# Attention, experts, state-space mixer and channel mix on one core: router steps reordered and tap sums moved between stages

**Profiler page.** The page is one execution under the profiler, slowest core; times in us unless marked ns, Lnnn a source line. Parts: engine busy times, 40 slices in busy tenths (PEclk is TensorE's granted clock), DMA queues, the critical chain, the costliest instruction groups (busy, mean ns, idle before and its releaser), DMA issues. The chain is left out here.

```text
span 2090.0 us, 31211 instructions
## 1 busy us (share of the span) xinstructions
PE 1741.2 (83%) x11293; PEld 1329.0 (64%) x11293; DVE 1389.6 (66%) x3309; ACT 876.3 (42%) x1573; POOL 831.9 (40%) x870
## 2 busy tenths in 40 slices
PE   7878999799979996884347999999999730997998
PEld 4456776577757775663236877777887500885776
DVE  4556896688767886772887787878531157457774
ACT  1222443244324441441645564646576343115553
POOL 1210454225522453255001545454588566004544
PEclk8868998799989997995568999999999965998999
DMA  4000011101111111022422657566667460541111
GB/s 144 20 23 20 22 62 35 61 11 53 53 40 34 33 43 33 23 65 75 124 39 59 173 148 181 147 172 154 181 173 183 90 193 22 162 142 36 42 50 61
DMA packets 237636, 176.68 MB, mean 85 GB/s; under 512 B 81212, under 2 KB 231716, under 8 KB 237356
## 3 DMA queue, kind: packets, MB, share of 16 engines
q1 hardware_dynamic: 208968, 145.00, 23.6%
q0 software_dynamic: 18432, 27.54, 6.2%
q10 hardware_dynamic: 10084, 2.15, 0.5%
HBM read 133.39 MB, written 41.26 MB: 84 GB/s over the span
## 5 line engine op out<-in xcount | busy, mean ns | idle before, releaser
L1403 PE MATMUL ps<-late,w 128*128 128x256 f32 x1536 | 360.4, 385 | 2.9 <-ACT late L1571 2.9
L1403 PEld LDWEIGHTS ps<-late,w 128*128 128x128 f32 x1536 | 285.1, 192 | 39.5 <-ACT late L1571 5.3
L1298 POOL DMA_INDIRECT acc<-late,token_index x96 | 166.7, 1736 | 232.5 <-DVE late L1738 206.9
L579 POOL TENSOR_TENSOR numerators<-numerators,eps_kv_sum 128x272 f32<-128x272 f32 x64 | 48.7, 761 | 416.2 <-DVE numerators L1011 415.6
L1571 ACT ACTIVATE late<-ps,b_columns 128x256 f32<-128x256 f32 x384 | 158.7, 471 | 123.5 <-PE ps L1403 122.9
L1289 POOL DMA_INDIRECT gathered<-hrow,token_index x96 | 100.7, 1049 | 123.1 <-DMA token_index<-idx_dram 94.5
L949 DVE TENSOR_REDUCE key_max<-ps 128x8 f32<-128x512 f32 x128 | 82.3, 684 | 92.8 <-PE ps L700 92.6
L1738 DVE TENSOR_SCALAR late<-ps,gathered,inverse_sums 128x256 f32<-128x256 f32 x96 | 47.7, 538 | 133.0 <-PE ps L1427 128.4
L766 PEld LDWEIGHTS ps<-kv_blocks,query_featuresT 128*128 128x128 f32 x1024 | 122.9, 197 | 1.2 <-issue 1.0
L766 PE MATMUL ps<-kv_blocks,query_featuresT 128*128 128x34 f32 x1024 | 123.3, 277 | 0.0
L861 ACT ACTIVATE query_featuresT<-ps 128x512 f32<-128x512 f32 x128 | 75.4, 589 | 79.1 <-PE ps L756 79.1
(11 more groups left out here) (333 smaller groups left out, 4203.0 us busy)
## 6 DMA issues: line engine op xcount, KB each, us to landing
w<-in_L_ffn_W_dram SPq DMA_DIRECT2D x48, 1024.0 KB, 6.2
toeplitz_reversed<-kernel_dram SPq DMA_DIRECT2D x32, 512.0 KB, 3.9
w<-in_L_ffn_W_dram SPq DMA_DIRECT2D x48, 256.0 KB, 7.0
x_tiles<-in_L_attn_query_dram SPq DMA_DIRECT2D x16, 512.0 KB, 4.2
x_again<-in_L_attn_query_dram SPq DMA_DIRECT2D x16, 512.0 KB, 4.0
acc<-x_again SPq DMA_DIRECT2D x16, 512.0 KB, 2.9
hrow<-expert_in SPq DMA_DIRECT2D x16, 512.0 KB, 2.9
x_all<-acc SPq DMA_DIRECT2D x16, 512.0 KB, 8.3
```

The lines of the kernel that those rows point to most:

```text
L1298: pool.indirect_dma_start(out=acc, out_offset=bass.IndirectOffsetOnAxis(idx[:, e // EG % 2, e % EG, t:t + 1], 0), in_=y[:, e % 3, t, :], i ...
L1403: m = pe.matmul(ps[HID[n % 3]][:, j % 2 * CAP:(j % 2 + 1) * CAP], w1[:, e % NW, j // 2 * KH + k, j % 2 * P:j % 2 * P + P], xgT[:, e % 2, k ...
```

**Starting point.**

- median of 3 runs: 2103.74 us (2103.74 to 2106.94)
- profiled execution, its own time: 2091.82 us
- span of the profile: 2090.0 us
- PE busy: 1741.2 us (83%)
- DVE busy: 1389.6 us (66%)
- ACT busy: 876.3 us (42%)
- POOL busy: 831.9 us (40%)
- mean granted TensorE clock: 0.889

**Task.**

```python
h = _layernorm(x) * (1 + cb) + sb          # after linear attention, layer 0
x = x + gb * _L0_ffn_ref(h, ...)

def _L0_ffn_ref(x, Wr, W1, b1, W2, b2):    # E = 48 experts, cap = 256 tokens each
    xf = x.reshape(-1, D)
    logits = xf @ Wr.T
    vals, idx = jax.lax.top_k(logits.T, cap)
    w = jax.nn.softmax(vals, axis=-1)
    xg = xf[idx]
    h = gelu(einsum('ecd,esdm->ecsm', xg, W1) + b1[:, None])
    y = einsum('ecsm,esmk->ecsk', h, W2) + b2[:, None]
    y = y.reshape(E, cap, D) * w[..., None]
    return jnp.zeros_like(xf).at[idx.reshape(-1)].add(y.reshape(-1, D))

def _ssm_forward(x, A_log, B, C, D):       # layer 1, on layernorm(x) * (1 + ca) + sa
    P = exp(t[:, None, None] * A_log[None])
    K = einsum('lsm,sm->lm', P, C.T * B) * sign[:, None]   # the filter's taps
    return causal_depthwise_conv(x, K) + x * D
```

**Change tried.** The last group's router steps no longer wait in the order for the whole of the preceding group's: when that group's part 5 is out, the last group's parts and the rest of the preceding group's alternate. The last store of `x_again` is issued ahead of the last logits. In the last expert TensorE makes the transposes of expert 45 after two of the eight pieces and the outputs of expert 46 after five, and the transposes of expert 46 at its end. The 16 tap steps move from the mixer to the end of the experts, three ahead of the last expert's transposes and thirteen behind them, with three banks instead of two; the taps are kept in the buffers of `w1` and `gathered` and stored in two transfers by SyncE, and the mixer's waits go by a semaphore that both stages share.

```diff
@@ -178,8 +178,13 @@
                 next(side, None)
                 yield
             if t - 3 >= b * TB and (t - 3) % G == G - 1:
-                run(side)
-                side = steps("router", (t - 3) // G, 8)
+                if (t - 3) // G == NG - 1:
+                    while ("router", 5, NG - 2) not in order:
+                        next(side)
+                    unfinished.append(steps("router", NG - 1, 8))
+                else:
+                    run(side)
+                    side = steps("router", (t - 3) // G, 8)
         unfinished.append(side)
 
     def key_groups(b):
@@ -627,11 +632,11 @@
                 elif (name, part) == ("router", 6):
                     sp.wait_ge(h2_mod, i + 1)
                     sp.dma_start(hrow_t[:, i * G:i * G + G, 0:D], h2[:, :, :]).then_inc(st_h2, 16)
+                    if i == NG - 1:
+                        first_sums(i)
                 elif (name, part) == ("router", 7):
                     sp.wait_ge(lg_ready, i + 1)
                     sp.dma_start(logits_dram[:, i * 512:i * 512 + 512], lg[:, :]).then_inc(st_lg, 16)
-                    if i == NG - 1:
-                        first_sums(i)
                     if i % BG == BG - 1 and i // BG + 2 < B:
                         expert_rows(i // BG + 2)
 
@@ -1151,6 +1156,7 @@
         ld_w1, ld_w2, gathered, scattered = sems("ld_w1_", NW), sems("ld_w2_", NW), sems("gathered", NX), sems("scattered", 2)
         ld_b2, ld_b1, ld_idx, st_idx, ld_conv, ld_logits = (
             sem("ld_b2"), sem("ld_b1"), sem("ld_idx"), sem("st_idx"), sem("ld_conv"), sems("ld_logits", NGROUP))
+        taps_summed, taps_copied = sem("taps_summed"), sem("taps_copied")
         st_zeros, st_weights = sem("st_tap_zeros"), sem("st_weights")
         tables_made = sem("tables_made")
         pool_made, b1_turned, b1_ready = sem("expert_masks"), sem("b1_turned"), sem("b1_ready")
@@ -1196,6 +1202,15 @@
             if 4 <= part < 4 + CONV_Q:
                 return "octet", part - 4
             return None, None
+
+        def new_taps(channels):
+
+            inside = channels.start < IN_W1
+            rows, at = (w1[0:4], channels.start) if inside else (xg[0:4], channels.start - IN_W1)
+            return view(rows, [P, channels.stop - channels.start], [1, P], at=at * P)
+
+        TAP_STEPS = MC // 4
+        IN_W1 = NW * SK * M // P
 
         def search(e):
 
@@ -1274,7 +1289,7 @@
                     pool.tensor_scalar(tile_power[:, chs], pw[:, :, 0], 1.0, None, ALU.mult).then_inc(step.sem, 1)
                     pool.wait_ge(step.sem, step.up())
                     pool.tensor_tensor(pw[:, :, 0::2], pw[:, :, 0::2], view(b4[:, chs], [1, CH], [0, P // 2 + 1]), ALU.mult)
-                    pool.tensor_tensor(pw[:, :, 1::2], pw[:, :, 1::2], view(minus_b4[:, chs], [1, CH], [0, P // 2]), ALU.mult)
+                    pool.tensor_tensor(pw[:, :, 1::2], pw[:, :, 1::2], view(minus_b4[:, chs], [1, CH], [0, P // 2]), ALU.mult).then_inc(signed_powers, 1)
                 kind, q = conv_part(e)
                 if kind == "octet":
                     chs = chs_of(q)
@@ -1336,6 +1351,10 @@
             for e in range(NW, EX):
                 sp.wait_ge(out_mm, e - NW + 1)
                 weights(e)
+            taps_dram = kernel_dram.rearrange("(g m) n -> g m n", g=4)
+            for part in (slice(0, IN_W1), slice(IN_W1, MC)):
+                sp.wait_ge(taps_copied, part.stop // 4)
+                sp.dma_start(taps_dram[:, part, 0:P], new_taps(part)).then_inc(c.taps_stored, 16)
             sp.wait_ge(st_zeros, 16)
             for e in (EX - 2, EX - 1):
                 sp.wait_ge(scattered[e % 2], scatters(e))
@@ -1426,6 +1445,20 @@
                     for k in range(KH):
                         m = pe.transpose(ps[BACK][:, t * D + k * P:t * D + k * P + P], yT[:, e % 2, k, t * P:t * P + P], c.ident[:, :])
                 m.then_inc(y_turned, 1)
+
+            def taps_step(n):
+
+                bank = ps[HID[n % 3]]
+                if n >= 3:
+                    pe.wait_ge(taps_copied, n - 2)
+                elif n == 0:
+                    pe.wait_ge(h_ready, 4 * EX)
+                    pe.wait_ge(signed_powers, CONV_Q)
+                    pe.wait_ge(ld_conv, 16 * 14)
+                    pe.wait_ge(conv_made, 1)
+                pe.matmul(bank[0:4, :], quarter[:, :], outof[:, 4 * n:4 * n + 4, 1:P + 1], start=True, stop=False, skip_group_check=True)
+                pe.matmul(bank[0:4, P - 1::P], c.ident[0:4, 0:4], d4[:, 4 * n:4 * n + 4], start=False, stop=True,
+                          skip_group_check=True).then_inc(taps_summed, 1)
 
             def search_step(e, n):
                 g = search(e)
@@ -1480,10 +1513,23 @@
                             search_step(e, 3 * (e % EG) + j // 4)
                         if j == 4 and e // EG + 1 < NGROUP and 1 <= e % EG <= 4:
                             compact(e // EG + 1, 2 * (e % EG) - 1)
-                if e >= 2:
+                        if e == EX - 1 and j == 1:
+                            turn_back(e - 2)
+                        if e == EX - 1 and j == 4:
+                            output(e - 1)
+                if e == EX - 1:
+                    turn_back(e - 1)
+                    continue
+                if e >= 2 and e != EX:
                     turn_back(e - 2)
                 if 1 <= e <= EX:
                     output(e - 1)
+                if e == EX:
+                    for n in range(3):
+                        taps_step(n)
+                elif e == EX + 1:
+                    for n in range(3, TAP_STEPS):
+                        taps_step(n)
                 if e < EX:
                     search_step(e, 3 * (e % EG) + 2)
                 if e // EG + 1 < NGROUP and e % EG < 4:
@@ -1579,6 +1625,12 @@
                 if e % EG == 4 and e // EG + 1 < NGROUP:
                     send_index(e // EG + 1)
                 conv_steps(e)
+            for n in range(TAP_STEPS):
+                act.wait_ge(taps_summed, n + 1)
+                if 4 * n == IN_W1:
+                    act.wait_ge(y_ready, EX)
+                act.activation(new_taps(slice(4 * n, 4 * n + 4)), ps[HID[n % 3]][0:4, :].rearrange("g (m l) -> g m l", m=4),
+                               ACT.Copy).then_inc(taps_copied, 1)
 
         def dve_program():
             step = c.dve_step
@@ -1866,7 +1918,6 @@
         gated, aggr, rows_kept, shifts, normal, half_scaled, h3_part = (
             sem(n) for n in ("gated", "mix_aggr", "mix_rows_kept", "mix_shifts", "mix_normal", "half_scaled", "h3_part"))
         h3_done, cleared = sem("h3_done"), sem("banks_cleared")
-        taps_summed, taps_copied, st_taps = sem("taps_summed"), sem("taps_copied"), sem("st_taps")
         states_mm, scanned, state_ready, conv_mm, conv_out, conv_turned, conv_added = (
             sem(n) for n in ("states_mm", "scanned", "state_ready", "conv_mm", "conv_out", "conv_turned", "conv_added"))
 
@@ -1881,9 +1932,7 @@
             NU = NT // U
             st_, mv, rs = tb("mix_stats", [P, U, 6]), tb("mix_mean_var", [P, 2, U, 2]), tb("mix_rstd", [P, 2, 3, U])
             minus_half = tb("mix_minus_half", [P, U])
-            new_taps = view(h3[0:4, :, :], [P, MC], [1, P])
             ROWS = 2
-            TAPS = (6, 7)
 
             def bank_row(b, kind):
 
@@ -1899,25 +1948,6 @@
                         sp.dma_start(ca_row[:, b, :], everyone(mod1[b, CA, :])).then_inc(ld_scale[b], 16)
                         sp.dma_start(sa_row[:, b, :], everyone(mod1[b, SA, :])).then_inc(ld_scale[b], 16)
                 sp.wait_ge(h3_done, 1)
-
-            def pe_taps():
-
-                for n in range(2 * NQ):
-                    bank = ps[TAPS[n % 2]]
-                    if n >= 2:
-                        pe.wait_ge(taps_copied, n - 1)
-                    pe.matmul(bank[0:4, :], conv["quarter"][:, :], conv["outof"][:, 4 * n:4 * n + 4, 1:P + 1], start=True, stop=False,
-                              skip_group_check=True)
-                    pe.matmul(bank[0:4, P - 1::P], c.ident[0:4, 0:4], conv["d_by_quarter"][:, 4 * n:4 * n + 4], start=False, stop=True,
-                              skip_group_check=True).then_inc(taps_summed, 1)
-
-            def act_taps():
-                for n in range(2 * NQ):
-                    act.wait_ge(taps_summed, n + 1)
-                    act.activation(new_taps[:, 4 * n:4 * n + 4, :], ps[TAPS[n % 2]][0:4, :].rearrange("g (m l) -> g m l", m=4),
-                                   ACT.Copy).then_inc(taps_copied, 1)
-                act.wait_ge(taps_copied, 2 * NQ)
-                act.dma_start(kernel_dram.rearrange("(g m) n -> g m n", g=4)[:, :, 0:P], new_taps).then_inc(st_taps, 16)
 
             def pool_norm():
                 pool.memset(minus_half[:, :], -0.5).then_inc(c.pool_step.sem, 1)
@@ -1967,7 +1997,7 @@
 
                 def shift(g):
                     if g == 0:
-                        dve.wait_ge(st_taps, 16)
```

(6 more changed lines are left out.)

**Forecast.** The prediction took the kernel as a chain of stages with barriers, bound by each stage's last engine to arrive; -6.8 + 4.4 - 1.5 = -3.9 us from 2103.74 us gave 2099.8 us, range 2095.0 to 2105.0.

**Effect.** The edit hardly moved the run time (-0.49%).

| | before | after |
|---|---|---|
| median | 2103.72 us (20 runs) | 2091.4 us (20 runs) |
| ratio, 95% interval | | 0.9951, 0.9935 to 0.9966 |
| span of the profiled execution | 2090.0 us | 2088.5 us |
| mean granted TensorE clock | 0.889 | 0.886 |

The kernel became faster by 0.49%, some 10.3 us (2103.72 x 0.0049), with 7.2 to 13.7 us in the interval. The spans of the two profiled executions differ by only 1.5 us: in the one of after, all work up to the last addition to `x_again` ended at 963.77 us, in the one of before at 957.82 us.

A forecast was written before the change was run, and what follows sets the result against it.

The forecast's parts named there:

- the experts' tail: End of the experts: taps' store ends the stage, SyncE pays 4.7 us at the barrier again, next stage later: +4.4 us.
- estimate of where SyncE arrives: End of the experts: TensorE ends near 1675.0, last copy and store's issue take 1.2 us, so SyncE arrives at 1676.2.
- The router: End of attention: last group's statistics no longer wait for the preceding group's logits, the whole chain moves forward: -6.8 us.
- The mixer's start: Start of the mixer: of the first shift's 3.1 us wait for stored taps about 1.5 us comes back: -1.5 us.
- The way to a slower kernel: Experts' tail: clock falls in gaps, tap products take 1.86 us, thirteen steps last about 11 us longer; near 2111 us.

**Why the prediction was wrong.**

The main cause of the measured 0.49% (interval 0.34% to 0.65%) is the order of the last group's router steps, with the earlier last store of `x_again`. With these two edits alone, the kernel's ratio to the one before was 0.996 (0.9936 to 0.9984), and the stretch from the last addition of attention to the experts' first load fell from 27.91 to 20.07 us in its trace and in that of the whole change. With the two taken back out of the changed kernel, that stretch was 27.93 us again and the ratio 0.9982, with an interval (0.9961 to 1.0004) that includes 1. The prediction was 2099.8 us, a gain of 3.9 us, and the time of 2091.4 us lies below its range of 2095.0 to 2105.0. By the traces the gain is 8.9 us (summed below), and of the 5.0 us between the two the first step below makes 4.3.

- **The step that failed: the experts' tail.** The tail is the stretch from the last expert's first product to the mixer's first load. The prediction put the last taps' store at the end of the stage and then added 4.7 us, because SyncE had waited that long at the barrier; that made +4.4 us. Measured, the tail went from 32.03 to 32.14 us: +0.1 us. The 4.7 us were no price of the barrier. GpSimd's drain, the instruction with which it enters the barrier, began at 1666.9 among the last expert's scatters and ran for 8.96 us, to 1675.9, and SyncE, there at 1671.8, waited for it; the row of the wait names TensorE as releaser, which had drained at 1659.2. In all five traces the barrier at the end of the experts closed some 0.6 us behind the last drain. With the taps' store the last comer, it closed 0.6 us after 1674.8; with the taps put back into the mixer, the wait of 4.7 us was there again. So the taps filled a wait that the stage had anyway, and overran it by 2.8 us (1672.0 to 1674.8), about what the earlier outputs had taken from it. The prediction's estimate of where SyncE arrives held: 1676.2 against 1674.8, where 1.2 us of the difference is the earlier start of the last expert in that trace.

- **The router: right mechanism, too small.** Foreseen were 6.8 us, because VectorE began the last group's statistics only behind the preceding group's logits, and that delay is gone. The stretch from the last addition to the experts' first load lost 7.84 us. The prediction left out the store: before, the last store of `x_again` was issued at 981.81, behind the last logits at 981.45, and SyncE came to the barrier at 985.0, 3.6 us behind the logits' issue; after, it came 2.1 us behind it (981.05 to 983.1). That is 1.5 us more, and the logits' products, 3.65 us instead of 3.28, took 0.4 back. The order and the store were not run apart; this split is read from the trace.

- **The mixer's start: about right, and half given back.** Foreseen were 1.5 us from the first write of `h_by_channel`, which no longer waits for the stored taps. The stretch from the mixer's first load to the convolution's first load of taps lost 2.2 us, and 1.46 us in the changed kernel without the router order; as foreseen the rest of VectorE's wait became one for GpSimd (3.39 us ahead of the second write). Not foreseen was a slower start of the convolution: with the taps gone TensorE idles 96 us instead of 77 ahead of it, and its first 128 products took 8.28 us instead of 7.22, with the granted clock at 0.50 (1.2 GHz) through the first half and 0.86 in the second, where it had been 0.61 and 1.00. That the longer idle time is the cause was not tried.

- **The way to a slower kernel did not come about.** It was a fall of TensorE's clock in the gaps of the experts' tail. The granted clock stayed at 1.00 from 1656 to 1674 us, where the taps are made, and each product took 1.02 us.

In sum the traces show -7.84 + 0.11 - 2.20 + 1.06 = -8.9 us (router, tail, mixer's start, first products), a ratio of 0.9958, inside the measured interval. The two spans are only 1.5 us apart because the rest, where the programs do the same work, took longer in the trace of after: 5.95 us up to the last addition, 0.7 us from the experts' first load to the last expert, 0.8 us in the channel mix. The other edits are worth little: without the router order the changed kernel's three later stretches (tail, mixer's start, first products) sum to half a microsecond less than before, and by its times alone a gain of up to 0.39% isn't excluded. With the taps left in the mixer and the rest of the change kept, the earlier outputs shorten the tail by 2.6 us (32.03 to 29.43); with the taps there as well, that is gone. Whether the kernel would be faster with the taps left in the mixer stays open: the interval of that kernel's ratio, 0.9941 (0.9916 to 0.9966), overlaps that of the whole change. Open too is why the channel mix, which nothing touches, took 205.45 us in the trace of after and 204.69 before.

The Trainium skill's page "PSUM — Partial Sum Buffer", section "Engine vs sequencer instructions", says that a drain waits until its engine is wholly idle. At the end of attention the trace agrees: GpSimd's drain ended at 977.2 us and its last operation at 977.1. At the end of the experts the profile has the last scatter's instruction end at 1669.5 and the drain only at 1675.9, so there the trace does not show what kept the engine from being idle.

**What to carry to other kernels.**

At a barrier, read each engine's own drain before pricing a wait: the engine that the wait names need not be the one that came last, and work that moves under another engine's drain costs only what runs past it. At the end of a stage, look for the last piece's serial chain standing in program order behind work that it doesn't need: here one reduction of the preceding group's logits held it for 6.77 us, of which VectorE was idle for 6.17. Before moving work off an engine, look at what that engine does next and at which clock.

**What the runs showed of the hardware.**

GpSimd's drain at the end of the experts took 8.92 to 9.02 us in all five traces (8.96, 8.92, 8.99, 8.95, 9.02) and began about 0.8 us after the start of the last expert's first scatter (1666.9 and 1666.11 in the kernel before). At the end of attention it took 4.37 to 4.38 us and ended with GpSimd's last operation (972.8 + 4.38 = 977.2, the operation 974.76 + 2.36 = 977.1). Behind the scatters it ended at 1675.9, some 4 us after they had landed (1667.96 + 3.7 = 1671.7); where nothing else came later, the stage was held that long. What the drain does in those 4 us no trace shows.

The convolution's first products, which follow a long idle time of TensorE, began at 0.50 of full speed in every trace (granted clock over their first 0.7 us or more). In the three kernels with the taps in the mixer, whose TensorE idled 77 us, the first 128 products took 7.22 to 7.26 us, in the two with the taps in the experts, 96 us idle, 8.09 and 8.28 us. That the length of the idle time itself is the cause was not tried.

The Trainium skill's page "Advanced Engine Details and Errata", section "Clock Domains", says that TensorE's array is gated to 1.2 GHz when idle. The trace agrees, with a granted clock of 0.50 from 1700 us to the first products in the kernels before and after.
